# The experts' second weights loaded and split inside attention, in shared memory, and bias products of three rows

### Which function is being tuned?

```python
xn = _layernorm(x)                                  # x: (4, 2048, 256)
x = x + attention(xn, ...) + experts(xn, ...)

# experts(x): 8192 rows of 256, 16 experts, the best 2 of each row
probs = softmax(x_flat @ Wr + br)
topk_w, topk_idx = top_k(probs, 2);  topk_w = topk_w / sum(topk_w)
h = x_flat @ W1[e] + b1[e]
h = gelu(_layernorm(h, g1[e], be1[e]))
out_e = h @ W2[e] + b2[e]
y = sum over the two experts of topk_w * out_e
```

### Which lines change?

The second weights' two halves move into a tile `late` that both stages share. During attention it holds the masked keys `km`, the convolution's input `pre` and one of its accumulators. The loads (`w2`, eight chunks of 512 KB) and both splits move into attention, staged in the tiles of the squares `qsq` and `ksq`, two chunks in flight instead of up to four. The experts' bias product contracts over 3 partitions instead of 128, so the bias tile is no longer cleared. The numbers in `PLACE` are all new.

```diff
+LATE = 16 * KB + 6 * B * (P + 3) * 4 + 4 * KB
...
-    "sp": {"biases": (-40, 22, 2), "const": (-25, 1, 1), "chunk": (-30, 4, E // 2), "load": (-16, 16, NU), ...
+    "sp": {"biases": (-40, 22, 2), "const": (-25, 1, 1), "load": (-16, 16, NU), ...
-    "dve": {"split": (-20, 4, E // 2), "owners": (6, 128, 9), "moments": (8, 16, NU), ...
+    "dve": {"owners": (30, 128, 9), "moments": (8, 16, NU), ...
...
+        pre = part(late, 16 * KB, pre_bytes).rearrange("p (k b t) -> p k b t", k=6, b=B)
+        acc = [part(late, 16 * KB + pre_bytes, 4 * KB).rearrange("p (o t) -> p o t", o=2), sb("acc1", [P, 2, W])[:]]
+        km = [part(late, 8 * KB * n, 8 * KB).rearrange("p (h k e s) -> p h k e s", h=2, k=8, e=2) for n in range(2)]
+        w2h, w2l = early_weights(late)
+        stage2 = [t[:].rearrange("p o t -> p (o t)") for t in (qsq, ksq)]
...
+            def load_second(m):
+                if m == 0:
+                    s_sum.wait(sp, NCH - 1, 1)
+                s_wlo2.wait_before(sp, m, 2, 1)
+                sp.dma_start(stage2[m % 2]..., a["w2"][:, 2 * m:2 * m + 2]).then_inc(s_in2.sem(m), 16)
...
+            def second_low(m):
+                if m == 0:
+                    s_hist.wait(dve, NCH - 1, 1)
+                    s_silu.wait(dve, NCH - 1, 3)
+                s_in2.wait(dve, m)
+                s_whi2.wait(dve, m, 1)
+                hi, lo = (t[:, 2 * m:2 * m + 2].rearrange("p e h n -> p (e h n)") for t in (w2h, w2l))
+                v.scalar_tensor_tensor(out=lo, in0=stage2[m % 2], scalar=SCALE_W, in1=hi, op0=ALU.mult, op1=ALU.subtract).then_inc(s_wlo2.sem, 1)
...
+            def second_high(m):
+                if m == 0:
+                    s_s.wait(act, NCH - 1, 8)
+                s_in2.wait(act, m)
+                act.activation(w2h[:, 2 * m:2 * m + 2]..., stage2[m % 2], ACT.Copy, scale=SCALE_W).then_inc(s_whi2.sem, 1)
...
-                if i < E // 2:
-                    sp.wait_ge(w_lo, i + 1)
...
-                    mm(o, ones3[:], brow[:, which, bass.ds(e, 1), :]..., start=True, stop=False)
+                    mm(o, ones3[0:3, :], brow[0:3, which, bass.ds(e, 1), :]..., start=True, stop=False)
...
-            pool.memset(brow[:, 1].rearrange("p e c -> p (e c)").bitcast(F32), 0.0).then_inc(b_zero[1], 1)
-            v.memset(brow[:, 0].rearrange("p e c -> p (e c)").bitcast(F32), 0.0).then_inc(b_zero[0], 1)
```

More of the change, by code:

```diff
@@ L46 @@
 EARLY = 42 * KB
+LATE = 16 * KB + 6 * B * (P + 3) * 4 + 4 * KB
 PLACES = 16
-STRIDE = {'load': 8, 'rows': 8, 'route': 8, 'stats': 8, 'moments': 8, 'bias': 8, 'logit': 8, 'high': 8, 'root': 8, 'normal': 8, 'low': 8, 'blank': 8, 'pair': 6.5, 'tail': 6.5, 'scat0': 6.5, 'scat1': 6.5, 'scat2': 6.5, 'scat3': 6.5, 'we': 5, 'first': 1}
-COUNT = {'rank0': 1, 'rank1': 1, 'rank2': 1, 'rank3': 1, 'r_max': 1, 'r_inv': 1, 'r_top0': 1, 'r_key0': 1, 'r_rest': 1, 'r_top1': 1, 'r_key1': 1, 'r_wts': 1, 'r_scan': 1, 'r_base': 1, 'r_slot0': 1, 'r_slot1': 1, 'r_tile0': 1, 'r_tile1': 1, 'r_tile2': 1, 'r_exp': 1, 'r_shift': 1, 'r_prob': 1, 'r_rank0': 1, 'r_rank1': 1, 'r_fresh': 1, 'r_both': 1, 'r_off0': 1, 'r_off1': 1, 'r_off2': 1, 'r_mine0': 1, 'r_mine1': 1, 'prep': 1, 'prepb': 1, 'prepw': 1, 'preph': 1, 'rl': 1, 'we': 16, 'first': 4}
+STRIDE = {'load': 8, 'rows': 8, 'route': 8, 'stats': 8, 'moments': 8, 'bias': 8, 'logit': 8, 'high': 8, 'root': 8, 'normal': 8, 'low': 8, 'blank': 8, 'pair': 6.5, 'tail': 6.5, 'scat0': 6.5, 'scat1': 6.5, 'scat2': 6.5, 'scat3': 6.5, 'we': 5, 'first': 1, 'w2': 1.0}
@@ new lines @@
+COUNT = {'rank0': 1, 'rank1': 1, 'rank2': 1, 'rank3': 1, 'r_max': 1, 'r_inv': 1, 'r_top0': 1, 'r_key0': 1, 'r_rest': 1, 'r_top1': 1, 'r_key1': 1, 'r_wts': 1, 'r_scan': 1, 'r_base': 1, 'r_slot0': 1, 'r_slot1': 1, 'r_tile0': 1, 'r_tile1': 1, 'r_tile2': 1, 'r_exp': 1, 'r_shift': 1, 'r_prob': 1, 'r_rank0': 1, 'r_rank1': 1, 'r_fresh': 1, 'r_both': 1, 'r_off0': 1, 'r_off1': 1, 'r_off2': 1, 'r_mine0': 1, 'r_mine1': 1, 'prep': 1, 'prepb': 1, 'prepw': 1, 'preph': 1, 'rl': 1, 'we': 16, 'first': 4, 'w2': 8}
@@ L52 @@
 PLACE = {
[3 rows of a table removed]
-    'pool': {'root': -128.33136, 'normal': -124.53884, 'low': -124.34727, 'state': -86.83567, 'res': -59.65326, 'r_shift': 8.99527, 'r_prob': 16.91195, 'r_rank0': 17.72661, 'r_rank1': 38.40455, 'r_fresh': 45.22872, 'r_both': 39.79594, 'r_off0': 48.99702, 'r_off1': 49.54518, 'r_off2': 51.32445, 'r_mine0': 55.78999, 'r_mine1': 58.36946, 'preph': -140.69197, 'prep': -137.30347, 'scat0': 56.60964, 'scat1': 58.35146, 'scat2': 58.4644, 'scat3': 60.7467},
-    'sp': {'load': -148.28016, 'rows': -128.93928, 'route': -125.97059, 'att': -127.80276, 'out': -59.90546, 'blank': -71.25749, 'xa': -75.17071, 'pair': 51.74922, 'prep': -148.02451, 'prepb': -128.53494, 'we': 57.96585, 'first': 173.20151},
[3 rows of a table added]
@@ new lines @@
+    'pool': {'root': -92.68737, 'normal': -92.5388, 'low': -90.72337, 'state': -44.51986, 'res': -17.92095, 'r_shift': 46.45446, 'r_prob': 51.53283, 'r_rank0': 52.63859, 'r_rank1': 73.69835, 'r_fresh': 78.42638, 'r_both': 74.0501, 'r_off0': 84.97932, 'r_off1': 86.18606, 'r_off2': 100.13348, 'r_mine0': 106.52658, 'r_mine1': 106.58999, 'preph': -97.99671, 'prep': -88.44947, 'scat0': 108.26345, 'scat1': 112.34862, 'scat2': 113.72357, 'scat3': 114.40288},
+    'sp': {'load': -123.27631, 'rows': -105.83041, 'route': -97.94142, 'att': -100.95895, 'out': -32.43342, 'blank': -39.93618, 'xa': -40.29829, 'pair': 88.90962, 'prep': -122.26843, 'prepb': -101.08937, 'we': 109.02987, 'first': 211.69374, 'w2': 182.62425},
@@ L151 @@
 PLACE_E = {
-    "sp": {"biases": (-40, 22, 2), "const": (-25, 1, 1), "chunk": (-30, 4, E // 2), "load": (-16, 16, NU), "tail": (-17, 128, 9), "base": (40, 64, NCH)},
+    "sp": {"biases": (-40, 22, 2), "const": (-25, 1, 1), "load": (-16, 16, NU), "tail": (-17, 128, 9), "base": (40, 64, NCH)},
     "pe": {"first": (0, 16, NU), "flip": (34, 16, NU), "second": (68, 16, NU)},
-    "dve": {"split": (-20, 4, E // 2), "owners": (6, 128, 9), "moments": (8, 16, NU), "norm": (24, 16, NU), "low": (57, 16, NU)},
-    "act": {"split": (-21, 4, E // 2), "gelu": (42, 16, NU), "high": (52, 16, NU), "out": (77, 16, NU)},
+    "dve": {"owners": (30, 128, 9), "moments": (8, 16, NU), "norm": (24, 16, NU), "low": (57, 16, NU)},
+    "act": {"gelu": (42, 16, NU), "high": (52, 16, NU), "out": (77, 16, NU)},
     "pool": {"root": (14, 16, NU), "out0": (83, 16, NU), "out1": (89, 16, NU)},
@@ L224, in program @@
         early = sb("early", [P, EARLY // 2], F16)
+        late = sb("late", [P, LATE // 2], F16)
         at_out, f_in = Landed([sem("at_out")]), Landed([sem(f"f_in{n}") for n in range(4)])
-        attention(nc, a, sb, sem, ident, xsort, xrows, bias_rows, eid, dexp, early, at_out, f_in)
+        attention(nc, a, sb, sem, ident, xsort, xrows, bias_rows, eid, dexp, early, late, at_out, f_in)
         mid = ExitStack()
@@ L230, in program, with attention @@
             base = sb("resident", [P, NCH, B * D], F32, mid)
-            experts(nc, a, sb, sem, ident, xsort, y_tok, bias_rows, base, eid, dexp, early, at_out, f_in)
+            experts(nc, a, sb, sem, ident, xsort, y_tok, bias_rows, base, eid, dexp, early, late, at_out, f_in)
             combine(nc, a, sb, sem, y_tok, base, f_in)
-def attention(nc, a, sb_, sem_, ident, xsort, xrows, bias_rows, eid, dexp, early, at_out, f_in):
+def attention(nc, a, sb_, sem_, ident, xsort, xrows, bias_rows, eid, dexp, early, late, at_out, f_in):
     ctx = ExitStack()
@@ L280, in attention @@
         xT = [part(early, at * KB, 4 * KB, F16).rearrange("p (c t) -> p c t", c=4) for at in (34, 38, 30)]
-        pre = sb("pre", [P, 6, B, P + 3])
-        acc = [sb(f"acc{n}", [P, 2, W]) for n in range(2)]
+        pre_bytes = 6 * B * (P + 3) * 4
+        pre = part(late, 16 * KB, pre_bytes).rearrange("p (k b t) -> p k b t", k=6, b=B)
+        acc = [part(late, 16 * KB + pre_bytes, 4 * KB).rearrange("p (o t) -> p o t", o=2), sb("acc1", [P, 2, W])[:]]
         qt = [sb(f"qt{n}", [P, 2, W]) for n in range(2)]
@@ L287, in attention @@
         ksq = sb("ksq", [P, 2, W])
-        km = [sb(f"km{n}", [P, 2, 8, 2, 64]) for n in range(2)]
+        km = [part(late, 8 * KB * n, 8 * KB).rearrange("p (h k e s) -> p h k e s", h=2, k=8, e=2) for n in range(2)]
+        w2h, w2l = early_weights(late)
+        stage2 = [t[:].rearrange("p o t -> p (o t)") for t in (qsq, ksq)]
         sumT = sb("sumT", [P, W])
@@ L357, in attention @@
         xt_in = [sem(f"xt_in{n}") for n in range(3)]
+        s_in2, s_whi2, s_wlo2 = landed("stage2_in", 2), sig("late_hi", 1), sig("late_lo", 1)
         s_in, s_whi, s_wlo = landed("stage_in", 2), sig("early_hi", 1), sig("early_lo", 1)
@@ L493, in load_weight @@
                 sp.dma_start(stage[k % 2], a["w1"][:, early_expert(k)]).then_inc(s_in.sem(k), 16)
+            def load_second(m):
+                if m == 0:
+                    s_sum.wait(sp, NCH - 1, 1)
+                s_wlo2.wait_before(sp, m, 2, 1)
```

(53 more changed lines are left out.)

### Where does the old version spend its time?

The page is one execution under the profiler, slowest core; times in us unless marked ns, Lnnn a source line. Parts: engine busy times, 40 slices in busy tenths (PEclk is TensorE's granted clock), DMA queues, the critical chain, the costliest instruction groups (busy, mean ns, idle before and its releaser), DMA issues. The chain is left out here.

```text
span 1014.3 us, 30168 instructions
## 1 busy us (share of the span) xinstructions
PE 826.9 (82%) x10661; PEld 584.7 (58%) x10661; DVE 813.7 (80%) x1765; ACT 662.8 (65%) x1343; POOL 555.0 (55%) x497
## 2 busy tenths in 40 slices
PE   0799999999999897798999998629999999999000
PEld 0355566555666554455566556427999999997000
DVE  5898999999978988988998986358777777876265
ACT  2677887677788575567877785137777877778000
POOL 4544455454411221568786687415888888878100
PEclk9899999899999899799999999769999999999555
DMA  6534668867866390425766564486999889882599
GB/s 194 147 106 108 179 139 200 227 137 183 216 109 146 98 240 1 115 84 185 212 192 170 181 205 155 125 243 131 184 186 190 187 192 184 175 164 83 186 420 387
DMA packets 251835, 176.68 MB, mean 174 GB/s; under 512 B 171695, under 2 KB 231573, under 8 KB 251686
## 3 DMA queue, kind: packets, MB, share of 16 engines
q1 hardware_dynamic: 235180, 128.33, 53.6%
q0 software_dynamic: 13056, 33.84, 9.9%
q10 hardware_dynamic: 3456, 12.58, 3.1%
HBM read 60.85 MB, written 80.30 MB: 139 GB/s over the span
## 5 line engine op out<-in xcount | busy, mean ns | idle before, releaser
L597 DVE SCALAR_TENSOR_TENSOR acc<-pre,taps,acc 128x512 f32<-128x512 f32 x288 | 242.6, 883 | 3.4 <-ACT acc L844 3.2
L1088 POOL DMA_INDIRECT xsort<-xpair,slots x128 | 137.8, 1077 | 61.4 <-issue 60.6
L1432 POOL DMA_INDIRECT y_tok<-ys,dest x144 | 146.6, 1018 | 39.7 <-issue 35.4
L1141 PE MATMUL bank<-early,wh 128*128 128x512 f16 x512 | 152.4, 386 | 8.9 <-DVE both_x L616 4.1
L1507 ACT ACTIVATE gl<-tb,be,g 128x128 f32<-128x128 f32 x288 | 108.3, 456 | 49.5 <-PE tb L1474 49.4
L668 DVE TENSOR_TENSOR sc<-sbank,causal 128x512 f32<-128x512 f32 x128 | 87.6, 685 | 32.8 <-ACT sc L911 24.6
L1199 PEld LDWEIGHTS sbank<-qt,km 32*128 32x128 f32 x2048 | 71.9, 190 | 60.4 <-issue 33.0
L911 ACT ACTIVATE sc<-sbank 128x256 f32<-128x256 f32 x128 | 49.2, 384 | 87.5 <-PE sbank L1199 84.8
L1199 PE MATMUL sbank<-qt,km 32*128 32x128 f32 (+1 forms) x2048 | 90.0, 287 | 18.6 <-DVE sc L668 15.7
L1558 DVE BATCH_NORM_STATS2 st<-hb 128x6 f32<-128x256 f32 x144 | 54.9, 423 | 45.4 <-PE hb L1455 44.6
L1426 POOL TENSOR_TENSOR rs<-vr,half_f 128x2 f32<-128x2 f32 x72 | 66.8, 927 | 28.0 <-DVE vr L1565 27.2
(11 more groups left out here) (202 smaller groups left out, 2071.1 us busy)
## 6 DMA issues: line engine op xcount, KB each, us to landing
xsort<-blank SPq DMA_DIRECT2D x16, 1170.0 KB, 8.5
early<-in_x SPq DMA_DIRECT2D x16, 512.0 KB, 4.0
xrows_hl<-early SPq DMA_DIRECT2D x16, 512.0 KB, 3.1
xa<-in_x SPq DMA_DIRECT2D x16, 512.0 KB
attn_rows<-at SPq DMA_DIRECT2D x16, 512.0 KB
xpair<-xrows_hl SPq DMA_DIRECT2D x16, 512.0 KB, 6.5
resident<-attn_rows SPq DMA_DIRECT2D x16, 512.0 KB
y<-y_tok SPq DMA_DIRECT2D x16, 512.0 KB
```

The lines of the kernel that those rows point to most:

```text
L597: ins = v.scalar_tensor_tensor(out=y, in0=pre[:, blk, :, j:j + P], scalar=taps[:, blk, j:j + 1], in1=y, op0=ALU.mult, op1=ALU.add)
L1088: pool.indirect_dma_start(out=xsort, out_offset=bass.IndirectOffsetOnAxis(ap=slots[:, s, g * B + b:g * B + b + 1], axis=0), in_=xpair[g % ...
L1141: last = mm(bank(name, i)[:], w[:, m, h, o * P:(o + 1) * P], x[:, part + h, :], start=n == 0, stop=n == 5)
L1432: pool.indirect_dma_start(out=y_tok, out_offset=bass.IndirectOffsetOnAxis(ap=dest[:, 2 * u + k:2 * u + k + 1], axis=0), in_=ys[u % 4][:, k ...
```

### What were the times without the change?

| | |
|---|---|
| median of 3 runs | 1015.92 us (1012.97 to 1018.09) |
| profiled execution, own time | 1016.08 us |
| its span | 1014.3 us |
| mean granted clock of TensorE | 0.927 |
| busy over the span | PE 82%, DVE 80%, ACT 65%, POOL 55% |

### What was predicted before the run?

TensorE was taken to bound the experts. A 14 us earlier start, less 2.5 at attention's end and 5.5 for sorted-row loads, was taken as some 6.5 us off 1015.9: about 1009 us, between 1000 and 1020.

### What happened to the run time?

The kernel now needs 6.2% more time.

| | before | after |
|---|---|---|
| median of 10 runs | 1018.52 us | 1081.5 us (1076.8 to 1092.24) |
| ratio to before, with its 95% interval | | 1.0624 [1.0585, 1.0663] |
| span of the profiled execution | 1014.3 us | 1082.0 us |
| mean granted clock of TensorE | 0.927 | 0.921 |

A forecast was written before the change was run, and what follows sets the result against it.

The forecast's parts named there:

- three rows leave the columns streamed and the number of matmuls alike; I count nothing for it.: Experts' bias product: contracting over three rows instead of 128 changes neither streamed columns nor matmul count, so 0 us.
- The experts' earlier start: Boundary between attention and experts: without splits and clearing, first transpose back at about 672.5 instead of 686.7, 14 us gained.
- reached the end whole: Experts behind the boundary: TensorE is the limit, so whatever start the 72 units gain reaches the end undiminished.
- The four loads of sorted rows behind the last store: Boundary: loads formerly issued during attention now stand ahead of the barrier and the bias load, costing 5.5 us.
- the 6.5 that I took off: Whole kernel: first transpose back at about 680 instead of 686.7, some 6.5 us earlier, subtracted from 1015.9.
- I put 2.5 us on attention's end: End of attention: second weight loads ahead of step 14's store and step 15's residual load, some low parts early; 2.5 us.
- the strongest way to the slower side: End of attention: later scatters stall GpSimd, delaying the last residual sum; 12 us or more with weight waits gives 1022 us.

### Why was the prediction wrong?

**The cause of the outcome.** The kernel took 1081.5 us instead of 1018.5 mainly because of the experts' bias product over three partitions. With that product over 128 rows again, and all else as changed, it took 1029.7 us; with three rows alone in the kernel before, 1072.9 us in one run against a median of 1017.0. Each such product costs TensorE 0.208 us more: a unit of 256 slots has four and went from 3.49 to 4.32 us. Over 288 products that makes 59.9 us, and from first to last product the experts took 59.9 us less with 128 rows (258.2 us against 318.1). The smaller part of the loss is attention's late end, some 20 us, against which stand 14 us gained in the experts.

**The step that failed: "three rows leave the columns streamed and the number of matmuls alike; I count nothing for it."** Both halves are true, and the busy times bear them out (0.28 us a product against 0.27). The cost lies between the products. Passing from a 128-row product to a 3-row one took 0.20 us from start to start instead of 0.11, passing back 0.21, and the start after that 0.12 (medians 0.205, 0.210 and 0.120 against 0.109, together the 0.208). When each three-row product was issued twice in a row, the two were 0.12 us apart, and the second added 0.11 us to the unit; so the passages are charged, not the products. At each passage the next weight load was not pulled ahead of the product in front. With the bias product over 96 rows in the kernel before there was no gap, and the time was 1015.6 us in one run. The Trainium skill, in TensorEngine Tiling (Array Packing), section Key Properties, says "Changing tiling mode (not just tile) drains the TensorE", and its section Tiling Modes lists heights of 32, 64 and 128 rows; by that, 3 rows would take the array in another mode, and 96 rows in the same. The traces agree at 3 and at 96 rows. No bias product was run over 32 or 64 rows, but attention has products of 64 and of 32 rows already in the kernel before, and its trace has the same passage. At full clock the last 128-row transposes start at 84.14 and 84.25, 0.11 us apart, and the 64-row one behind them 0.20 us later; in the second pair below the passage from 32 rows to 128 takes 0.20 us too (the medians of 15 and of 128 such places are 0.203 and 0.198 us).

```profile
84.25 0.27 PE L1171 MATMUL bank<-ident,sumT 128*128 128x128 f32 x1
84.45 0.46 PE L1257 MATMUL bank<-ident,varT 64*128 64x64 f32 x4
...
63.09 0.27 PE L1220 MATMUL obank<-qt,sm 32*32 32x128 f32 x1
63.29 0.43 PE L1225 MATMUL obank<-sc,vbd 128*32 128x128 f32 x8
```

So the price of a passage, about 0.1 us, could have been read before the change: two passages a product and 288 products make 58 us. I had counted the streamed columns only. The Trainium skill, in TensorE: Matmul & The Clock Gate, section LDWEIGHTS (loading the stationary operand), lets the time of a weight load go by its columns and not by its rows. The trace agrees for the load itself (0.09 us for 3x128, 0.10 for 128x128), and the time was lost beside it.

**The experts' earlier start: right.** I expected 14 us: 1.8 us of clearing that falls away, and 12.4 us because the first transpose back, with the splits gone from VectorE, comes 7.5 us behind the experts' first product instead of 19.9. With 128 rows and all else as changed it came 6.8 us behind, the first moments 3.1 and the transpose 3.7 behind them. The experts took 14.0 us less than before from first to last product (258.2 against 272.2), and all of that was won by the eleventh unit's variance (34.4 us behind the first product against 48.4). What the start gained thus reached the end whole, as I had said. No run moved the splits alone; that they were what held the start rests on the trace of the kernel before, where VectorE's low parts, each group of them behind a wait for ScalarE, run from 669.4 to 681.7, up to the first moments at 682.2:

```profile
677.89 3.77 DVE L1537 SCALAR_TENSOR_TENSOR w2l<-resident,w2h 128x1024 f16<-128x1024 f32 x3 [1.93 <-ACT w2h L1496]
```

With three rows the transpose came only 10.1 us behind the first product. In TensorE's order three units' first products stand ahead of it, and there the granted clock stayed at 0.50 (1.2 GHz) until 702 us, so each half unit took 1.7 us; with 128 rows it rose at 695.5, 2.6 us behind the first product.

**The four loads of sorted rows behind the last store: right.** I had the 7.4 us from last store to first product growing by 5.5, less 1.8 for the clearing, to 11.1; it was 10.4. With 128 rows, and so with the clearing, it was 12.6: 5.2 us more for the loads. (My terms, 14.2 gained less 2.5 and 5.5, make 6.2 us and not the 6.5 that I took off.)

**"I put 2.5 us on attention's end": far too small.** This is the second step that failed, and by itself it would have missed: with 128 rows the kernel took 1029.7 us, above my 1020. The last store came 19.4 us later. Three parts of that can be told apart. The first: the second weights' eight chunks pass through two staging tiles, in rounds of 6.4 to 7.6 us, and in VectorE's order four rounds stand around the last gated products. The timeline of the kernel as changed shows the rounds on VectorE, each waiting for ScalarE, and one of ScalarE's, which waits for the DMA:

```profile
650.61 1.22 DVE L824 SCALAR_TENSOR_TENSOR late<-qsq,late 128x1024 f16<-128x1024 f32 x1 [2.72 <-ACT late L999]
...
655.88 1.06 ACT L999 ACTIVATE late<-qsq 128x1024 f16<-128x1024 f32 x1 [3.94 <-DMA qsq<-in_w]
657.04 1.23 DVE L824 SCALAR_TENSOR_TENSOR late<-qsq,late 128x1024 f16<-128x1024 f32 x1 [3.47 <-ACT late L999]
...
659.80 0.74 DVE L714 SCALAR_TENSOR_TENSOR og<-oc,gam,bank 128x512 f32<-128x512 f32 x1
...
664.61 2.29 DVE L824 SCALAR_TENSOR_TENSOR late<-qsq,late 128x1024 f16<-128x1024 f32 x1 [2.62 <-ACT late L999]
...
667.95 0.74 DVE L721 SCALAR_TENSOR_TENSOR og<-og,bet,gate 128x512 f32<-128x512 f32 x1
```

The first gated scaling of the last step started at 648.1 us before and 659.8 after; the last one ended at 650.8 and 668.7. My 2.5 us added up no such rounds. The first low part ran only at 650.6, because in ScalarE's order its high part stands behind the output copies of step 14, the last at 648.9. The loads also hold the end directly: SyncE issued the residual load of step 15 at 668.97, behind the last two loads of weights (666.92 and 668.06, each waiting for a low part), and of all that the last residual sum waited for, this load came last:

```profile
668.97 0.51 SPq L478 DMA_DIRECT2D xa<-in_x  x1
...
676.44 2.33 POOL L1056 TENSOR_TENSOR at<-at,xa 128x1024 f32<-128x1024 f32 x1 [0.26 <-DMA xa<-in_x]
```

With 128 rows that wait was 2.4 us. Taking the weights out there gave back 7.8 us (ratio 1.0042 instead of 1.0119; the intervals just overlap).

The second is what I named as the strongest way to the slower side: the scatters' later place on GpSimd. It was there, though not as I had it: GpSimd did not stall at the last state update, but its scatters, one every 1.27 us, stood ahead of the last two residual sums. Without the weights, the last store still came 16.9 us behind the last gated product, and with the scatters closer together 8.9, as before (8.6); the time fell by about 5.7 us. With the weights in place the scatters show less: there the store came 10.1 us behind the last gated product, and the last scatter was over at 676.2, just before the residual load landed. I had given this way, with the waits for weights, 1022 us as a whole; with 128 rows the kernel took 1029.7.

The third is left over. With 128 rows the kernel is 12.1 us over before by its ratio: 14.0 gained in the experts, 5.2 lost between the last store and their first product, so about 21 lost in attention (20.9 in the trace). About 8 of these went with the weights and about 6 more, once the weights were out, with the scatters, which leaves some 7 us to the new order of everything else. These sizes are rough, as the intervals of neighbouring runs overlap. Which item of the order costs the rest, no run here shows. In the kernel as changed the store of step 10 is 3.7 us late (530.2 against 526.5) and that of step 12 5.9 (602.6 against 596.7), ahead of the weights' first wait.

### What carries over to other kernels?

A small product between large ones is not free because it streams the same columns: look in the trace at start-to-start times on both sides of it, and keep zero rows in a product over 3 partitions if its neighbours use 128. Clearing the tile cost about 2 us once (12.6 us against 10.4 from last store to first product); leaving it out cost 60. Small products that stand next to each other pay the passage once: the second of a pair cost 0.11 us. Where busy time is near the whole span, compare the count of instructions per window, as busy time alone hides gaps between pipelined products. Work moved into an earlier stage with a short ring of staging tiles runs at the ring's pace: add its rounds up, and see which engine's order holds back the first one.

### What did the runs show of the hardware?

- A 3-row product between 128-row products: 0.208 us more of TensorE's time, about 0.1 us at each passage; next to none for a 96-row product between the same neighbours (unit 3.51 us against 3.49). The passages from 128 rows to 64 and from 32 to 128 in attention take 0.20 us from start to start.
- The profile gives the whole of those passages to a busy TensorE (200.00 of 200.00 us for 1483 products, and 200.00 as well for the 1835 with 128 rows and all else as changed); only the weight loads' row shows them as idle, as "issue", 0.21 us each.
- Fewer products in the same time did not lower the granted clock: it stayed 1.00, the 2.4 GHz level, from 740 to 940 us.
